# Recurrent attention with a gated feed-forward factor: the fifth and sixth tile's roots behind five loads of Wv, small factors in four transfers, the low-rank product last in ffn's streamed sums

### Which function is being tuned?

```python
xn = layernorm(x)
# recurrent layer
q, k, v = silu(xn @ Wq), silu(xn @ Wk), silu(xn @ Wv)
# per head and chunk, with decays lam_q, lam_k, lam_c and a causal decay mask:
#   o  = ((q_i @ k_i.T) * mask) @ v_i + lam_q * (q_i @ kv)
#   kv = lam_c * kv + (k_i * lam_k).T @ v_i
o = layernorm(o) * gamma + beta
s = (o * sigmoid(xn @ Wg1 @ Wg2)) @ Wo
# feed-forward factor, with a low-rank term in the weight
lilora = up_aux @ (lora_up @ (lora_down @ down_aux))      # rank 4
g = silu(xn @ W + b + xn @ lilora)
y = x + s * g
```

### What was edited?

Five things move or go. In the first stage the loads of the Wq slices 4 to 7 are issued ahead of the roots of tiles 2 and 3 that they stood behind or between. The roots of tiles 4 and 5 move from behind the third to behind the fifth load of Wv. The four separate transfers of the two small low-rank factors, and the clearing of their tiles, go: the factors and zeros lie beside `daux` and `uauxt` as 64 more columns, prepared on the host as a layout. The small products `t1` stand between the first steps of `WF`, after `lp` and `lu`. The low-rank product closes the `WF` banks of the first two blocks instead of opening them. The order of the weights and the limit of six are as before.

```diff
     s = [("ld", WQ, 0), ("ld", WQ, 1), ("ld", WQ, 2), ("xst", 0), ("xst", 1), ("xn", 0), ("xt", 0),
-         ("xn", 1), ("xt", 1), ("ld", WQ, 3), ("xst", 2), ("ld", WQ, 4), ("xst", 3), ("xn", 2), ("xn", 3)]
-    s += [("ld", w, k) for w in (WQ, WK) for k in range(8) if w != WQ or k >= 5] + [("small",)]
+         ("xn", 1), ("xt", 1), ("ld", WQ, 3), ("ld", WQ, 4), ("ld", WQ, 5), ("xst", 2), ("ld", WQ, 6),
+         ("ld", WQ, 7), ("xst", 3), ("xn", 2), ("xn", 3)]
+    s += [("ld", WK, k) for k in range(8)] + [("small",)] + [("ld", WF, k) for k in range(8)]
...
-    s += [("st", WK, k, 0) for k in range(4)] + both(WK)
-    s += [("ld", WF, k) for k in range(8)] + [("ld", WV, k) for k in range(3)]
-    s += [("half",), ("lp",), ("lu", 0), ("lu", 1), ("t1", 0), ("t1", 1), ("xst", 4), ("xst", 5),
-          ("xn", 4), ("xn", 5)]
-    s += [("ld", WV, k) for k in range(3, 8)]
-    s += [("st", WF, k, 0) for k in range(4)] + both(WF)
+    s += [("st", WK, k, 0) for k in range(4)] + both(WK) + [("half",)]
+    s += [("ld", WV, 0), ("ld", WV, 1), ("ld", WV, 2), ("ld", WV, 3), ("ld", WV, 4), ("xst", 4), ("xst", 5), ("xn", 4), ("xn", 5)]
+    s += [("ld", WV, k) for k in range(5, 8)]
+
+    s += [("lp",), ("lu", 0), ("lu", 1), ("st", WF, 0, 0), ("t1", 0), ("st", WF, 1, 0), ("t1", 1),
+          ("st", WF, 2, 0), ("st", WF, 3, 0)]
+    s += both(WF)
...
-    LUPB = mk("LUPB", [50, 64], BF16)
-    LDB = mk("LDB", [100, 64], BF16)
...
-    DAUXB = mk("DAUXB", [100, 1024], BF16, at=off["SAB"])
-    UAUXB = mk("UAUXB", [50, 1024], BF16, at=off["SAB"] + 2048)
+    DAUXB = mk("DAUXB", [100, 1088], BF16, at=off["YT"])
+    UAUXB = mk("UAUXB", [50, 1088], BF16, at=off["SAB"])
...
-                    if k == 0 and w == WF and u % 2 == 0:
-                        if u == 0:
-                            pe.wait_ge(*EMPTIED[("t1", b)])
...
-                        low_rank(b, u, stream_bank(w, b, u), stream_bank(w, b, u + 1))
...
-                    if k == 7:
+                    if k == 7 and w != WF:
                         mm.then_inc(s_u, 1)
+                    elif k == 7 and u % 2 == 1:
+                        if u == 1:
+                            pe.wait_ge(*EMPTIED[("lu", 1)])
+                            pe.wait_ge(*EMPTIED[("t1", b)])
+                        low_rank(b, u - 1, stream_bank(w, b, u - 1), stream_bank(w, b, u), last=True)
...
-        pool.memset(LDB[:], 0.0).then_inc(s_zero, 1)
-        pool.memset(LUPB[:], 0.0).then_inc(s_zero, 1)
...
             elif kind == "small":
-                pool.wait_ge(s_zero, 2)
                 pool.dma_start(out=DAUXB[:], in_=ddaux).then_inc(s_c, 16)
                 pool.dma_start(out=UAUXB[:], in_=duaux).then_inc(s_c, 16)
...
-                for i in range(2):
-                    pool.dma_start(out=LDB[:, 32 * i:32 * i + 4], in_=dldown).then_inc(s_c, 16)
-                    pool.dma_start(out=LUPB[:, 32 * i:32 * i + 4], in_=dlup).then_inc(s_c, 16)
```

More of the change, by code:

```diff
@@ L193, in build @@
     dcol = nc.dram_tensor("cols", [128, 48], F32, kind="ExternalInput").ap()
[L194 to L197, removed]
+    ddaux = nc.dram_tensor("daux", [100, E + 64], F32, kind="ExternalInput").ap()
+    duaux = nc.dram_tensor("uauxt", [50, E + 64], F32, kind="ExternalInput").ap()
     dmaskt = nc.dram_tensor("maskt", [128, H * CH], BF16, kind="ExternalInput").ap()
@@ L278, in build @@
     s_cols = sem("cols_loaded")
-    s_zero = sem("factors_zeroed")
     s_m = sem("mask_loaded")
@@ L599, in act_program @@
             elif kind == "lp":
-                act.wait_ge(s_c, 8 * 16)
+                act.wait_ge(s_c, 4 * 16)
                 act.wait_ge(*summed(st))
@@ L673, in transposes, with low_rank @@
             return mm
-        def low_rank(b, u, bank0, bank1):
+        def low_rank(b, u, bank0, bank1, last=False):
             for j in range(2):
@@ L679, in low_rank @@
                     oc = 2 * (u + r) + j
[L680 to L683, removed]
+                    mm = pe.matmul(out[:, j * 256:(j + 1) * 256],
+                                   U4[64 + 32 * r:96 + 32 * r, oc * 128:(oc + 1) * 128],
+                                   D4[b % 2][64 + 32 * r:96 + 32 * r, :],
+                                   start=(j == 0 and not last), stop=(j == 1 and last),
+                                   tile_position=(64 + 32 * r, 0))
+                    if j == 1 and last:
+                        mm.then_inc(s_u, 1)
         for st in STEPS:
@@ L743, in pe_program @@
                                            XNT[b][:, k * 256:(k + 1) * 256],
-                                           start=(k == 0 and j == 0 and w != WF),
-                                           stop=(k == 7 and j == 1))
-                    if k == 7:
+                                           start=(k == 0 and j == 0),
+                                           stop=(k == 7 and j == 1 and w != WF))
+                    if k == 7 and w != WF:
                         mm.then_inc(s_u, 1)
+                    elif k == 7 and u % 2 == 1:
[3 more added lines that the diff above has]
+                        low_rank(b, u - 1, stream_bank(w, b, u - 1), stream_bank(w, b, u), last=True)
             elif kind == "lp":
                 pe.wait_ge(*bank_free(st))
-                pe.wait_ge(s_c, 8 * 16)
+                pe.wait_ge(s_c, 4 * 16)
                 for k in range(8):
                     mm = pe.matmul(bank(st)[:, k * 64:(k + 1) * 64],
-                                   DAUXB[:, k * 128:(k + 1) * 128], LDB[:],
+                                   DAUXB[:, k * 128:(k + 1) * 128], DAUXB[:, E:E + 64],
                                    start=(k == 0), stop=(k == 7))
@@ L758, in pe_program @@
                 pe.wait_ge(*bank_free(st))
-                pe.matmul(bank(st)[64:128, :], LUPB[:], UAUXB[:, h * 512:(h + 1) * 512],
+                pe.matmul(bank(st)[64:128, :], UAUXB[:, E:E + 64], UAUXB[:, h * 512:(h + 1) * 512],
                           start=True, stop=True, tile_position=(0, 64)).then_inc(s_u, 1)
@@ L1013, in cont, with beside @@
         return np.ascontiguousarray(a, dtype=f32)
+    def beside(aux, factor):
+        z = np.zeros((aux.shape[0], 28), dtype=f32)
+        return cont(np.concatenate([aux, factor, z, factor, z], axis=1))
     wg1 = np.asarray(L0_attn_Wg1, dtype=f32).reshape(8, 128, DH)
@@ L1024 @@
         "cols": cont(cols),
-        "ldownt": cont(np.asarray(L0_ffn_lora_down, dtype=f32).T),
-        "lup": cont(L0_ffn_lora_up),
-        "daux": cont(L0_ffn_down_aux),
-        "uauxt": cont(np.asarray(L0_ffn_up_aux, dtype=f32).T),
+        "daux": beside(np.asarray(L0_ffn_down_aux, dtype=f32), np.asarray(L0_ffn_lora_down, dtype=f32).T),
+        "uauxt": beside(np.asarray(L0_ffn_up_aux, dtype=f32).T, np.asarray(L0_ffn_lora_up, dtype=f32)),
         "maskt": cst["maskt"], "lamqb": cst["lamqb"], "identb": cst["identb"],
```

### What did one profiled run look like?

How to read it: one execution, slowest core, us unless ns; L and a number is a source line. 1 busy time by engine, 2 the same in 40 slices (tenths; PEclk the granted TensorE clock), 3 DMA queues, 4 the chain that set the end, 5 groups by cost and what they waited for, 6 DMA issues and landing times.

```text
span 391.0 us, 10729 instructions; the slowest of 8 cores (383.7 to 391.0 us)
## 1 busy us (share of the span) xinstructions
PE 369.7 (95%) x4082; PEld 286.1 (73%) x4082; DVE 161.9 (41%) x226; ACT 190.0 (49%) x383; POOL 148.4 (38%) x197
## 2 busy tenths in 40 slices
PE   6689989799999899999999999999999999998995
PEld 6568868375767788786788858886688578847885
DVE  2500003005458647760546334470536234625534
ACT  1215343543574565537445474536536742464470
POOL 3547221516275462643052800635043605251412
PEclk9999999899999999999999999999999999999998
DMA  7989997799800640440305011150304100200113
GB/s 167 186 114 159 154 178 163 103 186 225 244 2 5 171 153 2 161 163 2 110 3 216 2 38 73 62 159 0 109 2 163 55 2 32 80 0 2 57 54 109
DMA packets 16929, 37.75 MB, mean 97 GB/s; under 512 B 3290, under 2 KB 5466, under 8 KB 16880
## 3 DMA queue, kind: packets, MB, share of 16 engines
q1 hardware_dynamic: 9312, 26.01, 20.7%
q0 software_dynamic: 7568, 11.06, 19.3%
HBM read 39.74 MB, written 8.39 MB: 123 GB/s over the span
## 4 chain that ended last, share of the span: by engine, by line
PE 66%; DMA 18%; POOL 5%; issue 5%; DVE 4%; ACT 1%; SPq 1%; DVEq 0%; POOLq 0%; ACTq 0%
PE pr L808 38%; PE pr L819 11%; DMA RING<-x 6%; PE pr L671 5%; DMA WF<-wt 4%; DMA MASKT<-maskt 3%; DMA WK<-wk 3%; PE ps L849 2%; PE po L877 2%; DMA WV<-wv 2%; PE pr L891 1%; PE pr L832 1%; PE po L865 1%; PE pr L768 1%; POOL RING L977 1%
## 5 line engine op out<-in xcount | busy, mean ns | idle before, releaser
L940 POOL TENSOR_SCALAR VEO<-MVO 128x1 f32<-128x1 f32 x16 | 4.4, 277 | 148.0 <-DVE MVO L460 148.0
L499 DVE TENSOR_TENSOR SAB<-ps,MASKT 128x1024 bf16<-128x1024 f32 x32 | 39.2, 1224 | 48.5 <-PE ps L849 28.6
L660 ACT ACTIVATE UN<-pr,HALF 128x128 bf16<-128x128 bf16 x128 | 46.5, 471 | 16.1 <-PE pr L671 16.1
L808 PE MATMUL pr<-YT,WO 128*128 128x256 bf16 x448 | 51.9, 273 | 0.6 <-DVE SG L540 0.6
L819 PE MATMUL pr<-WV,XNT 128*128 128x512 bf16 x224 | 51.2, 379 | 0.0
L808 PEld LDWEIGHTS pr<-YT,WO 128*128 128x128 bf16 x448 | 43.0, 98 | 6.8 <-issue 1.9
L808 PE MATMUL pr<-XNT,WQ 128*128 128x256 bf16 x384 | 45.8, 273 | 0.0
L808 PE MATMUL pr<-XNT,WK 128*128 128x256 bf16 x384 | 45.0, 273 | 0.0
L808 PE MATMUL pr<-XNT,WF 128*128 128x256 bf16 x384 | 44.7, 273 | 0.0
L528 DVE SCALAR_TENSOR_TENSOR YT<-TH,UN 128x1024 bf16<-128x1024 f32 (+1 forms) x17 | 20.4, 1202 | 56.6 <-ACT UN L660 56.6
L808 PEld LDWEIGHTS pr<-XNT,WQ 128*128 128x128 bf16 x384 | 36.1, 98 | 7.0 <-issue 1.9
(11 more groups left out here) (115 smaller groups left out, 526.3 us busy)
## 6 DMA issues: line engine op xcount, KB each, us to landing
RING<-x SPq DMA_DIRECT2D x16, 512.0 KB, 7.5
RING<-xt SPq DMA_DIRECT2D x16, 512.0 KB, 4.4
y<-RING SPq DMA_DIRECT2D x14, 512.0 KB, 3.1
WQ<-wq POOLq DMA_DIRECT2D x8, 256.0 KB, 8.3
WK<-wk POOLq DMA_DIRECT2D x8, 256.0 KB, 9.8
WF<-wt POOLq DMA_DIRECT2D x8, 256.0 KB, 13.3
WV<-wv POOLq DMA_DIRECT2D x8, 256.0 KB, 10.2
WO<-wo POOLq DMA_DIRECT2D x8, 256.0 KB, 13.4
```

Of the source, the lines that this page charges most:

```text
L499: dve.tensor_tensor(out=SAB[:, w * 1024:(w + 1) * 1024], in0=PS[:], in1=MASKT[:, w * 1024:(w + 1) * 1024], op=ALU.mult).then_inc(s_mk, 1)
L660: ins = act.activation(out=UN[:, f * 128:(f + 1) * 128], in_=bank16(st)[:, f * 128:(f + 1) * 128], func=AF.Identity, bias=HALF[:, 8 + f:9 ...
L808: mm = pe.matmul(bank(st)[:, j * 256:(j + 1) * 256], WS[w][:, k * 1024 + oc * 128:k * 1024 + (oc + 1) * 128], src[:, k * 256:(k + 1) * 256 ...
```

### How long did it take before?

| what | kernel before |
|---|---|
| time, median of 3 runs | 390.76 us (390.47 to 391.9) |
| the profiled execution's own time | 392.62 us |
| its span on the slowest core (core 4) | 391.0 us |
| spans of the eight cores | 383.7 to 391.0 us |
| granted TensorE clock of the cores | 0.993 to 0.999 |
| PE matmul busy | 369.7 us (95%) |
| PE weight loads busy | 286.1 us (73%) |
| ScalarE / VectorE / GpSimd busy | 190.0 / 161.9 / 148.4 us |
| PE busy from 90 us to the end | 292.44 of 301.00 us |
| GpSimd's DMA queue | 11.06 MB, 19.3% of 16 engines' span |

### What happened to the run time?

Change in run time: -1.5%.

The changed kernel takes 385.44 us (median of 4 runs, 385.14 to 385.82) beside 391.24 us for the kernel before in the same runs. The ratio is 0.9853, with a 95% interval of 0.983 to 0.9876. The profiled execution took 385.14 us by its own time, and its span is 383.6 us on the slowest core, core 7. All times and ratios here leave out executions in which one die ran at a lower clock.

A forecast was written before the change was run, and what follows sets the result against it. Before 90 us PE waits for weights from a DMA system full except in two holes; afterwards PE is busy. Gains of 3.5 us (second hole) and 2 us (WF stage) sum to 5.5 us: 385.3 us, range 382.3 to 389.0.

The forecast's parts named there:

- the sum of 5.5 us: Whole kernel: 3.5 us from the second DMA hole plus 2 us at the WF stage, giving 385.3 us.
- the late Wv loads: DMA hole at 65.5 to 69.1 us: two Wv loads issued before the roots gain 3.5 of 4.1 us.
- the first 90 us move the rest: After 90 us PE is nearly always busy, so a gain in the first 90 us moves the whole rest by it.
- The early hole in the transfers: At 17.5 to 22.5 us, DMA share 0.67: closing it brings every later slice some 1.6 us earlier.
- the term of 2 us: WF stage ends about 2 us earlier, from the closed first hole, the WF wait and the low-rank product last together.
- The wait of 0.8 us for the last slice of WF: WF stage: PE's wait of 0.8 us for the last slice falls with the first hole closed.
- The low-rank product last: WF stage: PE multiplies WF slices where it waited 0.6 us for T and about as long before t1.
- The strongest way to the other side: Earlier Wq loads slow x tiles three and four, PE idles, its clock falls: 393 us; chance of slower 0.05.

### Why was the prediction right?

The forecast of 385.3 us met 385.44 us. The path was right: loads that GpSimd issues late, PE's waits for them, and the small products. That the sum of 5.5 us was met so closely is partly luck. It was made of 3.5 us for the late Wv loads and 2 us for all the rest; with the Wv loads put back alone the kernel took 387.9 us, so that, with 390.85 us for the kernel before, they are worth 2.4 us and all the rest 3.0 us. One term was 1 us too large, the other 1 us too small.

**The main cause.** The time is that of the slowest of eight cores, and in the kernel before one core of each pair was 4.0 us behind the other (mean spans 388.5 and 384.5 us). GpSimd's loads stood behind row roots that need an x tile, and on the core whose tile came later the loads were issued later, at two places, the last slices of Wq and the last five of Wv. With the loads of Wq and Wv moved ahead of the roots and the low-rank product last, the pairs come to 383.4 and 382.0 us. So 2.7 us of the 5.1 us that the slower core gains are the lead that its partner had, and the other 2.45 us are gained by both. The moves of loads close most of the gap: alone they give the slower core 3.0 us and the faster one 0.75. The low-rank product and the factors' transfers changed alone give 1.55 and 1.7 us. It needs all three parts: with the two moves of loads alone the kernel took 388.1 us, and with the Wq loads, the Wv loads or the low-rank product put back alone 387.1, 387.9 and 386.9 us (the first in two groups, 386.8 to 387.1 and 388.6 to 389.2).

**That the first 90 us move the rest: right.** On the slowest core from the first product of the queries with the state to the end it is 296.95 us before (94.05 to 391.0) and 296.6 us after (86.97 to 383.6).

**The late Wv loads with their wait and the lower clock, 3.5 us: too large.** Moved alone, these loads gave 2.5 us; put back alone in the kernel after, they cost 2.4 us. On the core that was read the size was right: from the start of the Wv stage to the first scores the slowest core took 19.7 us before and 15.8 us after. The step that failed took what one core of one profiled execution lost, 2.4 us of waiting and 1.7 us of clock, for what the slowest core gains in every execution. Core 0 of the same trace, with a span of 389.8 us nearly as slow as core 4, waited only 0.55 us for its fourth slice of Wv and took 16.4 us over the same way. It came to the Wv stage at 70.25 us, later than core 4, and lost 1.7 us to the mask behind the first scores.

**The early hole in the transfers, at 17.5 to 22.5 us, whose closing was to bring every later slice 1.6 us sooner: right in kind, too small.** The hole was there on the slower core of each pair (DMA shares of 0.59 to 0.87 on cores 0, 3, 4 and 6, against 0.96 to 1.07 on the others). Closing it alone gave 2.0 us. The parts of the term of 2 us, 1.6 us here and 0.8, 0.6 and 0.6 us below, add up to 3.6; why no more than 2 was counted the prediction does not say. On the slowest core the Wv stage started 2.6 us earlier (69.09 us before, 66.45 after).

**The wait of 0.8 us for the last slice of WF falls: wrong on the core that sets the time.** It is 0.9 us in the kernel after, since PE gets there sooner as well: at 60.38 us instead of 64.73. On the other seven cores it is 0.3 us or none.

**The low-rank product last, with slices of WF to multiply where PE had waited 0.6 us twice: right, and worth more with the loads moved.** Put back alone it costs 1.4 us, near these 1.2 us. Without the moves of loads it and the factors' transfers together gave 1.25 us, on top of them 2.7 us. In the kernel with the loads where they were before, PE waited 1.8 and 2.0 us for the last slice of WF on two of the slower cores, and so gave back there what it had saved.

**The factors' four transfers: no term, and they held PE.** In the kernel before PE waited 0.6 to 1.6 us ahead of the first small product on six cores, the four slower ones among them, and that product began within 0.2 us of the landing of the last of these transfers; with the transfers gone the wait was 0.3 us. With the Wv loads alone moved it was 1.3 to 1.9 us on the slower cores. How much of the time this is stays open, as the factors were not changed alone.

**The strongest way to the other side, x tiles delayed by the earlier Wq loads so that PE idles before their transposes: did not happen.** The fourth x tile's statistics began at 15.12 us on the slowest core, against 15.94 us on the slowest core before, and PE's waits for normalised tiles came to 2.5 us there, against 2.4 us.

The Trainium skill, page "HBM Reference", section "Specifications (TRN2)", says that the two NeuronCores of a domain share its bandwidth and asks for DMA-bound changes to be measured with both active. The runs agree as far as they go, in that the cores part in pairs, and that either of the two may be the slower one. That the two compete for the memory is argued from this and was not tested, as no run left one core of a pair idle.

### What carries over to other kernels?

Look at the spans of all cores before trusting the slowest one's trace: where neighbours differ by several microseconds, compare the two, and the place where they part is worth more than the longest wait on the slower one. A queue that issues loads should hold nothing that waits for other data, since one late tile then delays loads that do not need it, and the delay comes back at each later stage. A wait taken off a compute engine pays in full only when the transfers behind it come earlier too, so that such parts should be judged together as well as alone.

### What did the runs show of the hardware?

PE can stop in the middle of a group without any wait that the profile shows. With the fourth and fifth load of Wv behind the roots again, core 2 stood still after 3 of the 16 matmuls of one state product (timeline):

```profile
98.01 0.25 PE L889 MATMUL pr<-VO,KTM 128*64 128x64 bf16 x3
...
101.40 0.54 PE L889 MATMUL pr<-VO,KTM 128*64 128x64 bf16 x13 [3.14 <-issue]
```

The windows of that core around it show the DMA engines nearly full until PE goes on, and PE's clock at half, 1.2 GHz, in the 4.6 us behind:

```profile
core 2: us, PE busy (x) PEld busy (x) DVE busy (x) ACT busy (x) POOL busy (x), PEclk, DMA share, GB/s
...
98.00:101.40 3.40, 0.26 (x7) 0.14 (x5) 0.00 (x0) 0.95 (x3) 0.00 (x0) 0.83 0.92 346
101.40:106.00 4.60, 4.60 (x33) 3.35 (x33) 3.29 (x5) 0.44 (x1) 1.37 (x2) 0.50 0.08 31
```

From the first scores to the end core 2 took 307.4 us, core 0 of the same execution, without a stall, 301.4. This stall, at the same product, was 0.2 to 1.2 us on five cores of the kernel before, 0.2 and 0.4 us on two cores after the change, at most 1.8 us with the two moves of loads alone, at most 2.1 us with the Wq loads moved alone, and 2.3 and 3.1 us on two cores here. It may be part of why the ten executions of this kernel scatter over 4.4 us, where the four of the full change lie within 0.7 us. In 98.2 to 101.4 us one packet of the queue for instructions is among the 318 that the core's DMA engines moved. The Trainium skill, page "Runtime: NRT & Kernel Launch", section "Instruction fetch mechanics", says that an engine's sequencer fetches its next block of instructions over a DMA queue of its own. A fetch that came late behind the full engines would look like this, but no run took it apart from the rest.
